# One-hots of the first stage on VectorE from bf16 tables, with a new order of work on every engine

### What does this kernel compute?

```python
bidx = jnp.cumsum(patch_lens, axis=1) - 1
boundary_mask = boundary_mask.at[jnp.arange(bsz)[:, None], bidx].set(1)
plug = jnp.clip(jnp.cumsum(boundary_mask, axis=1) - 1, 0, plen - 1)
depool_out = depool[jnp.arange(bsz)[:, None], plug]   # depool: scan of a*s + u along the patches
return depool_out + h                                 # h = rmsnorm(embeds, g_res) @ W_in.T + b_in
x = x + _L0_xattn_ref(_layernorm(x), ctx_2048, ...)
x = x + _L0_attn_ref(_layernorm(x), ...)
x = x + _L0_ffn_ref(_layernorm(x), ...)
```

### What was edited?

`oh_hi` and `oh_lo` are laid out class by token instead of token by class. Two tables of the class numbers are filled by GpSimd's iota, the cells are copied to bf16, and VectorE compares them: one instruction for `oh_hi` (in place of 16 on GpSimd) and one per batch for `oh_lo` (from bf16 in place of int32). TensorE reads the one-hots with a stride. The lists of all four engines are ordered anew.

```diff
-        oh_hi = place("oh_hi", [P, B * NJ, 16], BF16, BIG + 88 * K)
-        oh_lo = place("oh_lo", [P, B * NJ, 32], BF16, BIG + 92 * K)
+        oh_hi = place("oh_hi", [P, 16, B * NJ], BF16, BIG + 88 * K)
+        oh_lo = place("oh_lo", [P, B, 32, NJ], BF16, BIG + 92 * K)
+        hi_const = place("hi_const", [P, 16, B * NJ], BF16, BIG + 107 * K)
+        lo_const = place("lo_const", [P, 32, NJ], BF16, BIG + 103 * K)
+        cell_hi_bf = place("cell_hi_bf", [P, B * NJ], BF16, BIG + 116 * K)
+        cell_lo_bf = place("cell_lo_bf", [P, B * NJ], BF16, BIG + 116 * K + 512)
...
             pool.iota(iota32[:], [[1, 32]], base=0, channel_multiplier=0, **exact).then_inc(consts2, 1)
+            pool.iota(hi_const[:], [[1, 16], [0, B * NJ]], base=0, channel_multiplier=0, **exact).then_inc(hot_consts, 1)
+            pool.iota(lo_const[:], [[1, 32], [0, NJ]], base=0, channel_multiplier=0, **exact).then_inc(hot_consts, 1)
...
-            pool.wait_ge(cells_ready, 1)
-            for h in range(16):
-                pool.tensor_scalar(oh_hi[:, :, h], cell_hi[:], float(h), None, ALU.is_equal).then_inc(rows_hot, 1)
             pool.wait_ge(rows_loaded, 32)
             gain_ctx(0)
+            root_ctx(0)
             add_b_in(0)
             gain_ctx(1)
-            root_ctx(0)
             gain_ctx(2)
             gain_ctx(3)
-            add_b_in(1)
             gain_ctx(4)
             gain_ctx(5)
+            add_b_in(1)
+            gain_ctx(6)
...
-            own.then(dve.tensor_scalar(cell_lo[:], cell[:], 31, None, ALU.bitwise_and))
-            dve.sem_inc(cells_ready, 1)
+            own.step(dve.tensor_scalar(cell_lo[:], cell[:], 31, None, ALU.bitwise_and))
+            own.join()
+            own.step(dve.tensor_copy(cell_hi_bf[:], cell_hi[:]))
+            own.step(dve.tensor_copy(cell_lo_bf[:], cell_lo[:]))
+            own.join()
...
+            def onehot_hi():
+
+                dve.wait_ge(hot_consts, 2)
+                dve.tensor_tensor(oh_hi[:], cell_hi_bf[:].unsqueeze(1).to_broadcast([P, 16, B * NJ]), hi_const[:],
+                                  ALU.is_equal).then_inc(rows_hot, 1)
+
             def onehot_lo(b):
 
-                dve.tensor_tensor(oh_lo[:, b * NJ:(b + 1) * NJ, :],
-                                  cell_lo[:, b * NJ:(b + 1) * NJ].unsqueeze(2).to_broadcast([P, NJ, 32]),
-                                  iota32[:].unsqueeze(1).to_broadcast([P, NJ, 32]), ALU.is_equal).then_inc(onehots, 1)
+                dve.wait_ge(hot_consts, 2)
+                dve.tensor_tensor(oh_lo[:, b], cell_lo_bf[:, b * NJ:(b + 1) * NJ].unsqueeze(1).to_broadcast([P, 32, NJ]),
+                                  lo_const[:], ALU.is_equal).then_inc(onehots, 1)
...
             dve.wait_ge(consts2, 6)
+            onehot_lo(0)
+            stats_in(4)
+            stats_in(5)
             dve.wait_ge(g_res_loaded, 16)
-            stats_in(4)
             keep_w_inT_lo(0)
-            stats_in(5)
             keep_w_inT_lo(1)
             keep_w_inT_lo(2)
             keep_w_inT_lo(3)
             keep_hnT_lo(0)
-            onehot_lo(0)
             stats_in(6)
+            keep_hnT_lo(1)
             stats_in(3)
             stats_in(7)
             first_roots(1)
-            keep_hnT_lo(1)
+            onehot_hi()
+            onehot_lo(1)
             second_roots(1)
...
-                pe.wait_ge(rows_hot, 16)
+                pe.wait_ge(rows_hot, 1)
...
-                    last = pe.matmul(banks[1 + b][0:16, 0:32], oh_hi[:, n, :], oh_lo[:, n, :],
+                    last = pe.matmul(banks[1 + b][0:16, 0:32], oh_hi[:, :, n], oh_lo[:, b, :, j],
...
             embed(0)
+            embed(1)
             count_hits(0)
-            embed(1)
+            count_hits(1)
+            spread_rows(0)
             turn_h(3)
-            spread_rows(0)
             embed(2)
             turn_h(4)
-            count_hits(1)
             embed(3)
             turn_h(5)
-            depool(0)
             spread_rows(1)
             embed(4)
+            depool(0)
+            embed(5)
+            depool(1)
...
-            turn_xn(4)
             depool(7)
+            turn_xn(4)
             turn_xn(5)
```

More of the change, by code:

```diff
@@ L294, in perceiver_layer @@
             sem(n) for n in ("var_ready", "rooted", "scales_ready", "normed", "xb_ready"))
-        cells_ready, rows_hot = sem("cells_ready"), sem("rows_hot")
+        hot_consts, rows_hot = sem("hot_consts"), sem("rows_hot")
         scanned, plug_ready, marked = sem("scanned"), sem("plug_ready"), sem("marked")
@@ L573, in scale_xn @@
                 scale_rows(ORDER[n], (att_var, n + 1), att_scale)
-            pool.wait_ge(cells_ready, 1)
-            for h in range(16):
-                pool.tensor_scalar(oh_hi[:, :, h], cell_hi[:], float(h), None, ALU.is_equal).then_inc(rows_hot, 1)
             pool.wait_ge(rows_loaded, 32)
             gain_ctx(0)
+            root_ctx(0)
             add_b_in(0)
             gain_ctx(1)
-            root_ctx(0)
             gain_ctx(2)
             gain_ctx(3)
-            add_b_in(1)
             gain_ctx(4)
             gain_ctx(5)
+            add_b_in(1)
+            gain_ctx(6)
             add_b_in(2)
             add_b_in(3)
-            gain_ctx(6)
-            gain_ctx(7)
             root_ctx(1)
@@ L594, in _ @@
             scale_xn(0)
+            scale_xn(1)
+            gain_ctx(7)
+            scale_xn(2)
             add_b_in(5)
             add_b_in(6)
-            scale_xn(1)
             pool.wait_ge(cols_loaded, 48)
             add_b_out(0)
-            scale_xn(2)
             add_b_out(1)
+            add_b_out(2)
             scale_xn(3)
             scale_xn(4)
-            add_b_out(2)
             add_b_in(7)
+            add_b_out(3)
             scale_xn(5)
-            for n in range(3, NT):
-                add_b_out(n)
+            add_b_out(4)
+            add_b_out(5)
+            add_b_out(6)
+            add_b_out(7)
             for n in range(B * NWIN * DC):
@@ L824, in _ @@
             norm_row(0)
+            norm_row(1)
             act.wait_ge(g_res_loaded, 16)
             keep_w_inT_hi(0)
-            norm_row(1)
+            keep_w_inT_hi(1)
             keep_hnT_hi(0)
-            keep_w_inT_hi(1)
             keep_w_inT_hi(2)
+            norm_row(2)
             keep_w_inT_hi(3)
-            norm_row(2)
             keep_hnT_hi(1)
@@ L836, in _ @@
             sum_ctx(2)
+            root_rows(2)
             keep_hnT_hi(2)
-            root_rows(2)
+            sum_ctx(3)
             root_rows(3)
@@ L841, in _ @@
             act.activation(exp_first[:], lnb[:], ACT.Exp)
-            sum_ctx(3)
             norm_row(3)
@@ L845, in _ @@
             scale_ctx(0)
+            keep_hnT_hi(3)
             sum_ctx(4)
+            keep_plug(0)
+            norm_row(5)
+            keep_hnT_hi(4)
             sum_ctx(5)
-            keep_hnT_hi(3)
-            keep_plug(0)
             act.wait_ge(consts2, 7)
             mark_late(0)
-            norm_row(5)
-            sum_ctx(6)
+            mark_late(1)
             scale_ctx(1)
             exp_gap_of(0)
-            keep_hnT_hi(4)
+            keep_hnT_hi(5)
             norm_row(6)
-            mark_late(1)
-            keep_hnT_hi(5)
+            sum_ctx(6)
+            sum_ctx(7)
             mark_late(2)
-            norm_row(7)
-            sum_ctx(7)
+            exp_gap_of(1)
             keep_plug(1)
             scale_ctx(2)
-            exp_gap_of(1)
             mark_late(3)
             exp_gap_of(2)
+            scale_ctx(3)
             keep_hnT_hi(6)
-            keep_hnT_hi(7)
+            exp_gap_of(3)
             mark_late(4)
-            scale_ctx(3)
-            exp_gap_of(3)
+            norm_row(7)
             mark_late(5)
-            split_wq(0)
             exp_gap_of(4)
             scale_ctx(4)
-            mark_late(6)
             exp_gap_of(5)
+            split_wq(0)
+            keep_hnT_hi(7)
             norm_xn(0)
-            mark_late(7)
             scale_ctx(5)
             norm_xn(1)
+            mark_late(6)
+            norm_xn(2)
+            keep_xnT(0)
             scale_ctx(6)
+            mark_late(7)
+            scale_ctx(7)
+            keep_xnT(1)
+            exp_gap_of(6)
             split_wq(1)
-            keep_xnT(0)
-            exp_gap_of(6)
+            split_wq(2)
             exp_gap_of(7)
-            norm_xn(2)
-            split_wq(2)
-            keep_xnT(1)
+            norm_xn(3)
             keep_xnT(2)
-            norm_xn(3)
             norm_xn(4)
-            scale_ctx(7)
             keep_xnT(3)
@@ L918, in _ @@
                     act.wait_ge(w_out_loaded, 16)
+                    if u == DC - 1:
+                        act.wait_ge(xb_ready, NT)
                     act.activation(w_out_hi[u][:], w_out_sb[:, u, :], ACT.Copy).then_inc(w_out_hi_ready, 1)
@@ L1179, in _ @@
             block_rows(0)
-            onehot_lo(1)
+            block_rows(1)
```

(48 more changed lines are left out.)

### What did one profiled run look like?

The page is one execution under the profiler, slowest core; times in us unless marked ns, Lnnn a source line. Parts: engine busy times, 40 slices in busy tenths (PEclk is TensorE's granted clock), DMA queues, the critical chain, the costliest instruction groups (busy, mean ns, idle before and its releaser), DMA issues.

```text
span 524.1 us, 10085 instructions
## 1 busy us (share of the span) xinstructions
PE 458.1 (87%) x3130; PEld 360.0 (69%) x3131; DVE 324.1 (62%) x462; ACT 203.4 (39%) x242; POOL 169.6 (32%) x213
## 2 busy tenths in 40 slices
PE   3489989999989999986159999999999999999971
PEld 3376648778755555876047888878888888887860
DVE  5736995874756777767856666666336666375320
ACT  3738873101115554432034444444115553342210
POOL 4999692000001222232030353323223545222111
PEclk9789999999999999997559999999999999999996
DMA  8970003000000000385156888797847697588421
GB/s 288 404 278 2 0 9 152 1 1 0 2 1 3 3 1 3 116 292 179 75 162 209 277 252 293 236 309 232 248 100 217 235 300 244 173 216 273 146 46 13
DMA packets 32715, 78.51 MB, mean 150 GB/s; under 512 B 5152, under 2 KB 5152, under 8 KB 32672
## 3 DMA queue, kind: packets, MB, share of 16 engines
q1 hardware_dynamic: 27392, 68.19, 37.5%
q0 software_dynamic: 4336, 9.44, 9.0%
q10 hardware_dynamic: 944, 0.33, 0.2%
HBM read 69.29 MB, written 9.44 MB: 150 GB/s over the span
## 4 chain that ended last, share of the span: by engine, by line
PE 57%; DVE 14%; ACT 10%; POOL 6%; issue 5%; DMA 5%; SPq 2%; DVEq 0%; ACTq 0%; POOLq 0%
PE bank L1810 15%; PE head_banks L1828 15%; ACT probsT L930 6%; DVE neg_max L1245 4%; DVE w_lo L1270 4%; PE head_banks L1659 3%; PE head_banks L1685 3%; PE bank L1645 3%; POOL oh_hi L577 3%; DMA w_raw<-in_L_ffn_W_dram 3%; PE bank L1634 2%; PE head_banks L1840 2%; ACT w_hi L941 2%; PE bank L1541 2%; PE bank L1757 2%
## 5 line engine op out<-in xcount | busy, mean ns | idle before, releaser
L1270 DVE TENSOR_TENSOR w_lo<-w_raw,w_hi 128x2048 f32 (+1 forms) x32 | 72.7, 2291 | 20.7 <-ACT w_hi L941 20.6
L941 ACT ACTIVATE w_hi<-w_raw 128x2048 f32 (+1 forms) x32 | 60.5, 1911 | 11.8 <-DMA w_raw<-in_L_ffn_W_dram 7.6
L1810 PE MATMUL bank<-w_hi,xT_hi 128*128 (+1 forms) x152 | 61.8, 407 | 2.5 <-DVE xT_lo L1413 1.4
L1828 PE MATMUL head_banks<-w_hi,hT_hi 128*128 x152 | 61.0, 401 | 3.1 <-DVE hT_lo L1427 3.1
L1810 PE MATMUL bank<-w_lo,xT_hi 128*128 (+1 forms) x152 | 59.8, 393 | 0.0
L1828 PE MATMUL head_banks<-w_hi,hT_lo 128*128 x152 | 59.4, 391 | 0.0
L1828 PE MATMUL head_banks<-w_lo,hT_hi 128*128 x152 | 59.3, 390 | 0.0
L612 POOL TENSOR_TENSOR oT_lo<-o_f,oT_hi 128x256 fp32r<-128x256 f32 x16 | 11.7, 730 | 119.1 <-DVE oT_hi L1282 119.1
L1245 DVE TENSOR_REDUCE neg_max<-head_banks 128x8 f32<-128x2048 f32 x16 | 36.7, 2292 | 19.4 <-PE head_banks L1659 19.4
L1810 PE MATMUL bank<-w_hi,xT_lo 128*128 (+1 forms) x152 | 47.4, 393 | 0.0
L1427 DVE SCALAR_TENSOR_TENSOR hT_lo<-head_banks,hT_hi 128x512 fp32r<-128x512 f32 x38 | 24.5, 687 | 33.4 <-ACT hT_hi L963 33.4
(11 more groups left out here) (264 smaller groups left out, 964.5 us busy)
## 6 DMA issues: line engine op xcount, KB each, us to landing
w_raw<-in_L_ffn_W_dram SPq DMA_DIRECT2D x34, 1024.0 KB, 5.8
b_row<-in_L_ffn_b_dram SPq DMA_DIRECT2D x20, 512.0 KB, 5.1
b_row<-in_L_ffn_b_dram SPq DMA_DIRECT2D x20, 256.0 KB, 4.7
ctx_sb<-in_ctx_dram SPq DMA_DIRECT2D x2, 2048.0 KB, 14.7
wq_raw<-in_L_attn_w_qkv_dram SPq DMA_DIRECT2D x4, 768.0 KB, 16.8
out_dram<-x_res SPq DMA_DIRECT2D x8, 256.0 KB, 5.0
x_rows<-x SPq DMA_DIRECT2D x8, 256.0 KB, 2.9
x_res<-in_x_dram SPq DMA_DIRECT2D x7, 256.0 KB, 8.0
```

Source lines behind the costliest of these rows:

```text
L941: act.activation(w_hi[:, bass.ds(base + q * QCOLS, QCOLS)], w_raw[:, q % 2, :], ACT.Copy).then_inc(hi_split, 1)
L1270: dve.tensor_tensor(w_lo[:, bass.ds(base + q * QCOLS, QCOLS)], w_raw[:, q % 2, :], w_hi[:, bass.ds(base + q * QCOLS, QCOLS)].bitcast(F32), ...
L1810: last = pe.matmul(banks[a], x_part[:, k, :], w[:, bass.ds(s + k * H + a * 512, 512)], start=(k == 0 and x_part is xT_hi and w is w_hi), s ...
L1828: last = pe.matmul(banks[4], h_part[:, k, :], w[:, bass.ds(s + DC * H + k * D, D)], start=(k == 0 and h_part is hT_hi and w is w_hi), stop ...
```

### How fast was the old version?

| | before |
|---|---|
| time, median of 3 | 528.0 us |
| the profiled execution, its time / its span | 526.19 / 524.1 us |
| granted clock of TensorE, mean | 0.953 |
| busy over the span: TensorE / VectorE / ScalarE / GpSimd | 458.1 / 324.1 / 203.4 / 169.6 us |
| first matmul of the attention's projections | 78.18 us |

### Did it help?

Change in run time: +1.5%.

The changed kernel took 535.44 us (534.0 to 536.81, 4 runs) beside 527.79 us for the kernel before on the same chip: ratio 1.0149, interval [1.0117, 1.0181]. It is slower by 7.65 us.

The account below looks back on a forecast made before the run. GpSimd, 16.6 us on oh_hi, was taken to bound the first stage. Gains of 6.4 + 0.8 + 0.5 less losses of 0.8 and 1.2 made 5.7 us, so 522.4 us, range 519.5 to 526.0.

Parts of the forecast that it names:

- The step that failed: TensorE's list from about 50 us on: full at clock 1.00, so an earlier start ends earlier if nobody else runs short.
- Freeing TensorE of the wait for `oh_hi`: First stage: TensorE's wait for GpSimd's last oh_hi goes from the path, 6.4 us gained.
- The smaller waits: Small later waits of TensorE in the first stage go, perhaps 0.5 us gained.
- the two losses forecast for the new lists: First stage: 0.8 us lost by work ahead of embed(0)'s parts of W_in, perhaps 1.2 us by a late tile 3.
- The delay of embed(0): oh_lo(0) and two copies, about 1.5 us, stand ahead of its W_in parts on VectorE; half may hide, 0.8 us lost.
- Half of the low clock back: TensorE's low clock from 25 us costs about 1.7 us; embed(1) ahead of the count gives about half back, 0.8 us.
- the first term: In the low clock's cost of about 1.7 us, the part for clock 0.50 from 25 to 30 us: 2.28 x 0.5.
- Tile 3 late: One-hots ahead of the second set of roots make tile 3 late and cost TensorE perhaps 1.2 us more.
- bf16 halves VectorE's compares: A guess that bf16 halves each one-hot compare of 2.28 us, leaving VectorE's total as it was with oh_hi added.
- The way to a slower time: Compares stay slow, 4.6 us ahead of W_in and roots; GpSimd, waiting at root_ctx(0), gives patches late: about 529 us; slower, chance 0.05.

### Why was the prediction wrong?

The change was forecast to take 522.4 us (519.5 to 526.0), 5.7 us less than before (528.0 less 5.7 is 522.3, a slip of 0.1 us). It took 535.4 us, 7.65 us more.

**The main cause is the order of GpSimd's list at the end of the first stage.** In it the row scales of the last three tiles of the attention's input (`scale_xn` 3 to 5) stand behind adds of the biases b_in and b_out that nobody needs so soon. The statistics of tile 3 were ready at 62.8 us, GpSimd finished adds until 67.98 us, and the scale was there at 72.1 us, its two one-column instructions stretched from 0.8 to 3.5 us beside VectorE's subtractions. TensorE was idle for 3.7 us waiting for rows scaled by it, the projections began 3.6 us late, and the granted clock, 0.50 in the stretch behind that idle time, made their first 36 matmuls 2.3 us longer. With nothing changed but those scales moved ahead of the adds, the kernel took 527.9 us, 7.5 of the 7.65 us back, and both effects on TensorE were gone. How much of it is the adds and how much the stretching that the order brought with it was not separated. Most of the rest of the miss lies in the one-hots: with the scales moved and, besides, plain int32 compares in the old layout, the kernel took 524.35 us. So of the 13.0 us between 522.4 and 535.4 us, 7.5 us are the order at the end of the list and 3.5 us the tables, the copies and the strides; the 1.9 us left are less than the scatter of the runs.

**The step that failed** was "From about 50 us on TensorE is full at clock 1.00, so whatever its list starts earlier, it ends earlier, as long as nobody else runs short." Somebody else ran short. TensorE did reach that point 0.8 us ahead, but GpSimd, relieved of 16.6 us of work at the start, became the engine that ended the stage. Its list was not followed to its end, in lines that the diff printed above leaves out: in the old list the scale of tile 3 follows one add and that of tile 5 two, in the new one the scale of tile 3 follows five, and those of tiles 4 and 5 come behind it. That GpSimd had become free overall (154.6 us busy in place of 169.6 us) told nothing, since an engine that works through a list in order can be late at one place for all its idle time elsewhere.

**Freeing TensorE of the wait for `oh_hi`**, sized at 6.4 us: right. The wait is gone in the changed kernel and in every variant but one: where VectorE wrote the one-hots with a stride, 3.1 us for `oh_hi` were left. The smaller waits, sized at 0.5 us, were 1.4 us, and went too: from 20 to 70 us TensorE was busy for all 50 us, before for 42.2 us. Moving `oh_hi` to VectorE as one int32 compare, with old lists and layout, took 522.0 us (ratio 0.9913 [0.9878, 0.9948]), which is what had been forecast for the change as a whole. So the mechanism was there, and the change's own form of it used up most of it: with the tables and the new layout in the old lists the kernel took 526.05 us. That 522.0 is so near to 522.4 is chance in part, as the two losses forecast for the new lists (0.8 and 1.2 us) have no place in the old ones.

**The price of the new layout**: missing from the sum altogether. TensorE reads one-hots with a step of 256 and 128 bytes, and 64 counting matmuls take 4.1 us in place of 1.8 us, 4.4 us for both batches. With contiguous operands and the same lists they took 1.8 and 1.9 us. It isn't the clock: the first 64 ran while the granted clock was 1.00. The Trainium skill, SBUF — State Buffer, section "Door 1: The DMA port swizzle", in its note on cachelines of 16 bytes, says that each access that crosses to a new line pays a penalty. This trace agrees, with 64 ns for a matmul of 32 columns at such a step (4.1 us over 64) against 28 ns packed (1.8 us over 64).

**The delay of embed(0)**, sized at 0.8 us: it was 2.9 us (19.65 against 16.76 us). Filling the two tables was not counted at all. With the new lists but plain int32 compares, no tables and no copies, embed(0) began at 17.85 us, so the order with plain compares costs 1.1 us, near the forecast, and the rest is the tables' and the copies'. While GpSimd's iotas ran, VectorE's conversion of the lengths took 2.82 us in place of 0.23 us, and with the tables filled later it was `var_eps` that took 1.78 us in place of 0.17 us, ending with the iota. The Trainium skill, SBUF — State Buffer, section "Who interferes with whom", has it that VectorE in a 2-port mode and GpSimd share a port pair, and that whoever issues first holds it for the whole instruction while "the other fully blocks". The two stretched VectorE instructions, a conversion and a `tensor_scalar`, are of the kinds that the section counts among those that can run in such a mode, and the trace agrees: each ended with an iota, and the `bn_stats` beside an iota weren't stretched.

**Half of the low clock back**, 0.8 us: no. The 0.50 from 25 to 30 us went, but in the middle of the second of the two counts, at 32.2 us, the granted clock fell to 0.50 again, with TensorE busy without a gap since 20 us, and it stayed there to 39 us: embed(2), from its first start to its last end, took 4.5 us in place of 3.0 us. The 1.7 us that the low clock was said to cost before was too much as well. The 64 counting matmuls, which made up 1.87 of the 2.28 us of the first term, took 1.76 us at full clock, and embed(1) took 3.75 us in place of 3.0 us: some 0.8 us in all. The clock came down without strides too. Packed one-hots (TensorE reads them contiguously) in the old lists, one count at a time, had a clock of 0.99 from 20 to 30 us and 1.00 behind it; packed one-hots in the new lists, where both counts run one behind the other and TensorE then waits for their result, had 0.50 from 31 to 34 us, and embed(2) took 4.6 us there.

**Tile 3 late**, 1.2 us: not seen in the changed kernel, where the longer counts filled that time. With packed one-hots in the new lists TensorE did wait, 1.96 us for the result of the counts.

**bf16 halves VectorE's compares**: right, 1.22 us in place of 2.28 us. But it bought nothing that the kernel needed: with compares of 2.28 us and packed one-hots the kernel was 3.5 to 4.0 us faster by the medians (2.8 to 4.4 us by the ratios), in either set of lists, than with compares of 1.22 us, tables and strides.

**The way to a slower time** had been seen in compares that stay slow and in GpSimd's early wait for the context's sums of squares (`root_ctx(0)`), at 529 us. Neither was it. Those waits, 13.2 us and the largest in the list of waits, were the same 13.2 us in the kernel that took 527.9 us.

What is not shown: the tables' and the strides' shares in those 3.5 to 4.0 us were not separated by a run of their own. The traces show 2 to 3 us of delay at the start of embed(0) and 4.4 us of longer counts, and part of both is taken up by waits that were there anyway.

### What carries over to other kernels?

Where a change frees an engine early and sets its list anew, follow that list to the end of the stage: for each step that somebody waits for, compare the moment at which its input is ready with the work that stands ahead of it, and put work that nobody waits for behind. A layout is paid at both ends: what makes a compare twice as fast can make a reader of it twice as slow, and tables that one engine writes can stop another that has nothing to do with them. Before a fast form is taken, try the plain one; here one int32 compare gave the whole gain that the tables, the copies and the strides didn't.

### What did the runs show of the hardware that had not been expected?

- A VectorE `tensor_tensor` of 2048 bf16 elements per partition took 1.22 us with a packed output, and 9.0 to 9.3 us with the output at a step of 32 or 64 bytes. The int32 form with a packed output took 2.28 us.
- 64 bf16 matmuls with 16 columns of weights and 32 moving columns took 1.8 us packed, and 4.1 us with a step of 256 bytes in the weights and 128 bytes in the moving operand, at the same granted clock of 1.00. At 0.50 the packed ones took 1.87 us, hardly more.
- The granted clock fell from 1.00 to 0.50 in the middle of the second of two such strided sets one behind the other, although the trace shows TensorE busy all that time.
- A GpSimd iota of 2048 bf16 elements, 1.9 to 2.0 us, held up a 128-column conversion or `tensor_scalar` of VectorE until it ended (2.82 us for 0.23 us, 1.78 us for 0.17 us). In the other direction, a GpSimd power of one column took 1.93 us in place of 0.57 us beside a VectorE subtraction of 1536 columns.
